# Attention output y formed in two halves of 512 tokens per image instead of four quarters of 256

**Profile.** The page is one execution under the profiler, slowest core; times in us unless marked ns, Lnnn a source line. Parts: engine busy times, 40 slices in busy tenths (PEclk is TensorE's granted clock), DMA queues, the critical chain, the costliest instruction groups (busy, mean ns, idle before and its releaser), DMA issues.

```text
span 1497.5 us, 30697 instructions
## 1 busy us (share of the span) xinstructions
PE 1383.0 (92%) x9148; PEld 823.6 (55%) x9148; DVE 1324.6 (88%) x2202; ACT 1187.4 (79%) x1740; POOL 439.2 (29%) x395
## 2 busy tenths in 40 slices
PE   5999999999999999999999999969999999999920
PEld 2666666666666666666666665544444444444410
DVE  5888899889988998899889999868888888999976
ACT  5888888888888888888888877736777776888866
POOL 4444345434543454345434544210000000000000
PEclk9999999999999999999999999989999999999965
DMA  6988888888888888898888899968999997677789
GB/s 202 192 205 204 210 217 210 205 212 213 210 203 210 217 210 205 209 217 208 204 206 222 208 229 213 228 156 302 332 331 319 333 332 295 220 255 260 260 314 387
DMA packets 656453, 358.08 MB, mean 239 GB/s; under 512 B 605600, under 2 KB 606496, under 8 KB 656160
## 3 DMA queue, kind: packets, MB, share of 16 engines
q1 hardware_dynamic: 656416, 357.63, 87.3%
HBM read 122.69 MB, written 83.89 MB: 138 GB/s over the span
## 4 chain that ended last, share of the span: by engine, by line
PE 84%; DVE 7%; DMA 3%; issue 3%; ACT 2%; POOL 0%; SPq 0%; DVEq 0%; ACTq 0%
PE psum L1097 22%; PE psum L1011 20%; PE psum L937 14%; PE psum L939 13%; PE psum L938 13%; DMA out<-zb 2%; PE psum L983 2%; DVE p L710 1%; DVE p L706 1%; DMA pT<-p 1%; ACT zb L620 1%; DVE zb L928 1%; ACT p L521 0%; ACT raw L598 0%; DVE zb L855 0%
## 5 line engine op out<-in xcount | busy, mean ns | idle before, releaser
L706 DVE TENSOR_SCALAR_CACHE_REDUCE p<-psum 128x1024 f32<-128x1024 f32 x256 | 312.5, 1221 | 78.2 <-PE psum L1011 78.0
L1011 PE MATMUL psum<-tp 128*128 128x512 f16 x1536 | 373.3, 379 | 4.1 <-POOL tp L460 4.1
L710 DVE SCALAR_TENSOR_TENSOR p<-p,rden 128x1024 bf16<-128x1024 f32 x256 | 362.6, 1416 | 4.3 <-ACT p L521 3.8
L545 ACT ACTIVATE p<-psum,shift 128x1024 f32<-128x1024 f32 x256 | 285.0, 1113 | 87.3 <-DVE p L706 86.7
L521 ACT ACTIVATE p<-p,rden 128x1024 f16<-128x1024 f32 x256 | 293.9, 1148 | 71.1 <-DVE rden L689 69.8
L937 PE MATMUL psum<-pT,g 128*128 128x256 f16 x1024 | 279.0, 272 | 22.6 <-issue 21.0
L939 PE MATMUL psum<-pT,g 128*128 128x256 f16 x1024 | 279.0, 273 | 0.0
L938 PE MATMUL psum<-pT,g 128*128 128x256 bf16 x1024 | 279.0, 272 | 0.0
L1011 PEld LDWEIGHTS psum<-tp 128*128 128x128 f16 x1536 | 147.5, 98 | 162.7 <-POOL tp L460 4.3
L474 POOL TENSOR_TENSOR y<-y 128x256 f16<-128x256 f32 x128 | 97.5, 762 | 449.4 <-DVE y L720 449.4
L468 POOL TENSOR_TENSOR x<-x 128x512 bf16<-128x512 f32 x126 | 194.3, 1542 | 23.5 <-ACT x L541 23.5
(11 more groups left out here) (133 smaller groups left out, 2271.6 us busy)
## 6 DMA issues: line engine op xcount, KB each, us to landing
xb<-x SPq DMA_DIRECT2D x32, 1024.0 KB, 8.2
z_scratch<-zb SPq DMA_DIRECT2D x32, 1024.0 KB, 10.1
out<-zb SPq DMA_DIRECT2D x64, 512.0 KB, 3.0
x<-x SPq DMA_DIRECT2D x31, 1024.0 KB, 5.9
xb<-z_scratch SPq DMA_DIRECT2D x44, 512.0 KB, 4.8
y_scratch<-y SPq DMA_DIRECT2D x32, 512.0 KB, 2.9
yb<-y_scratch SPq DMA_DIRECT2D x32, 512.0 KB, 5.3
words<-z_scratch SPq DMA_DIRECT2D x17, 512.0 KB, 5.5
```

Of the source, the lines that this page charges most:

```text
L545: eng.activation(p32[:, t % 2], S[t % 2].rearrange("p a n -> p (a n)"), ACT.Exp, bias=shift[:, t % 2:t % 2 + 1], scale=SCORE_F, accum_out= ...
L706: eng.tensor_scalar(p32[:, t % 2], S[t % 2].rearrange("p a n -> p (a n)"), -SCORE_F, None, ALU.mult, ALU.min, accum_out=shift[:, t % 2:t % ...
L710: eng.scalar_tensor_tensor(p16_lo[:, nt % RING], p32[:, nt % 2], rden[:, nt % 2:nt % 2 + 1], p16[:, nt % RING, 0], op0=ALU.mult, op1=ALU.s ...
L1011: last = eng.matmul(S[t % 2][:, h], tp16[:, par, 0, stat, rows], tp16[:, par, 1, mov, h * HALF:(h + 1) * HALF], start=(stat == 0 and mov = ...
```

**Starting point.**

| what | value |
|---|---|
| time, median of 3 (lowest to highest) | 1502.41 us (1499.96 to 1504.44) |
| the profiled execution: its time, its span | 1499.28 us, 1497.5 us |
| PE busy, share of the span | 1383.0 us, 92% |
| DVE busy | 1324.6 us, 88% |
| ACT busy | 1187.4 us, 79% |
| POOL busy | 439.2 us, 29% |
| chain of waits, PE's share; DVE's; DMA's | 84%; 7%; 3% |
| DMA `pT<-p` in that chain | 1% |
| y matmuls, 128x256, three lines | 1024 each, 272 to 273 ns |
| y move out of PSUM, 128x256, ACT, 400 us of the first stage | 53 times, 456 ns |
| y record and cast, 128x256, DVE, the same stretch | 53 times each, 419 and 276 ns |
| y low part, 128x256, POOL | 128 times, 762 ns |
| store of y, 512 KB | 32 times, 2.9 us to landing |

**Task.**

```python
# x: (32, 256, 32, 32) fp32; per image xf is 256 channels x 1024 tokens, IC = 128
g_x     = conv1x1(xf, Wg, bg).transpose(0, 2, 1)
theta_x = conv1x1(xf, Wth, bth).transpose(0, 2, 1)
phi_x   = conv1x1(xf, Wph, bph)
f       = jnp.einsum('bnc,bcm->bnm', theta_x, phi_x)      # 1024 x 1024 scores
p       = jax.nn.softmax(f, axis=-1)
y       = jnp.einsum('bnm,bmc->bnc', p, g_x)              # the part that changes
wy      = conv1x1(y.transpose(0, 2, 1), Ww, bw)
z       = batch_norm(wy, gamma, beta) + x                 # statistics over all images
# layer 1: sign(z), 3x3 convolution with binarized weights, batch norm, + z
```

**Modification.** y is formed in halves of 512 tokens, a quarter of a half in each step, over steps 6 and 7 of the image's own turn and 0 and 1 of the next (first half) and 2 to 5 of the next (second half). Moves, casts, statistics and low parts follow in halves. The transposition of y for the Gram matrix goes from step 0 to step 1, and the store of y from step 6 of the turn before to the same step 1, behind it. The second half of the last image is formed in two quarters at once. The second `y32` buffer lies in the weights' staging tile.

```diff
-NQ = 4
+NQ = 2
-        y32 = sb("y32", [P, 2, QW], fp32, pa)
+        y32 = [sb("y32", [P, QW], fp32, pa), wst.ap().rearrange("p a k i -> p (a k i)")[:, 0:QW]]
-        YB = [psum[:, 4, 0:QW], psum[:, 5, 0:QW]]
+        YB = [psum[:, 4, :], psum[:, 5, :]]
-        Y_EVAC = {0: (-1, 1), 2: (-1, 2), 4: (-1, 3), 6: (0, 0)}
-        Y_RUN = {0: (-1, 2), 2: (-1, 3), 4: (0, 0), 6: (0, 1)}
+        Y_EVAC = {2: (-1, 0), 6: (-1, 1)}
+        Y_RUN = {6: (0, 0, 0), 7: (0, 0, 1), 0: (-1, 0, 2), 1: (-1, 0, 3),
+                 2: (-1, 1, 0), 3: (-1, 1, 1), 4: (-1, 1, 2), 5: (-1, 1, 3)}
...
-                        wait_alone(eng, y_done, NQ * (bt - 1) + nt // 2 + 1)
+                        wait_alone(eng, y_done, NQ * (bt - 1) + nt // 4 + 1)
                         eng.dma_start_transpose(
                             pT[:, :, nt * P:(nt + 1) * P],
...
-                    if t == 0 and in_batch(b - 2):
+                    if t == 1 and in_batch(b - 2):
                         transpose_y(b - 2, par)
+                        eng.dma_start(y_dram[b - 2], y16[:, par]).then_inc(y_stored, 16)
...
-                    if t == 6 and in_batch(b - 1):
-                        wait_alone(eng, yl_ready, NQ * b)
-                        eng.dma_start(y_dram[b - 1], y16[:, 1 - par]).then_inc(y_stored, 16)
...
-            def y_part(b, par, q, second):
-                n = NQ * b + q
-                if not second:
-                    eng.wait_ge(pT_ready[2 * q], 16 * (b + 1))
-                    eng.wait_ge(pT_ready[2 * q + 1], 16 * (b + 1))
+            def y_part(b, par, h, part):
+                n = NQ * b + h
+                if part == 0:
+                    for t in range(4 * h, 4 * h + 4):
+                        eng.wait_ge(pT_ready[t], 16 * (b + 1))
                     eng.wait_ge(gl_ready, 2 * (b + 1))
                     wait_count(eng, y32_ready, n - 1)
-                cols = slice(q * QW, (q + 1) * QW)
-                for m in range(4 * second, 4 * second + 4):
-                    last = three(YB[q % 2], lambda a: g16[:, par, a, m], lambda a: pT_part[a][:, m, cols],
-                                 m == 0, m == NT - 1)
-                if second:
+                for m in range(2 * part, 2 * part + 2):
+                    last = three(YB[h], lambda a: g16[:, par, a, m],
+                                 lambda a: pT_part[a][:, m, h * HALF:(h + 1) * HALF], m == 0, m == NT - 1)
+                if part == 3:
                     last.then_inc(y_done, 1)
+
+            def y_last_half(par):
+                eng.wait_ge(y32_ready, NQ * B - 2)
+                for q in range(2):
+                    for t in (4 + 2 * q, 5 + 2 * q):
+                        eng.wait_ge(pT_ready[t], 16 * B)
+                    for m in range(NT):
+                        last = three(YB[1][:, q * N // 4:(q + 1) * N // 4], lambda a: g16[:, par, a, m],
+                                     lambda a: pT_part[a][:, m, (2 + q) * N // 4:(3 + q) * N // 4], m == 0, m == NT - 1)
+                    if q == 0:
+                        eng.wait_ge(exp_done, NT * B)
+                        wy_again(0, 0, 0)
+                last.then_inc(y_done, 1)
```

More of the change, by code:

```diff
@@ L145, in build @@
         alpha_g = sb("alpha_g", [P, KT], fp32)
-        stats_y = sb("stats_y", [P, B * NQ, 6], fp32)
+        stats_y = sb("stats_y", [P, B * 4, 6], fp32)
         mean_y = sb("mean_y", [P, 2], fp32)
@@ L362, in turn @@
                             p16[:, nt % RING].rearrange("p a n -> p (a n)")).then_inc(pT_ready[nt], 16)
-                    if t == 0 and in_batch(b - 2):
+                    if t == 1 and in_batch(b - 2):
                         transpose_y(b - 2, par)
+                        eng.dma_start(y_dram[b - 2], y16[:, par]).then_inc(y_stored, 16)
                     if isinstance(b, int) and (b, t) == (B, 6):
                         transpose_y(B - 1, 1 - par)
-                    if t == 6 and in_batch(b - 1):
-                        wait_alone(eng, yl_ready, NQ * b)
-                        eng.dma_start(y_dram[b - 1], y16[:, 1 - par]).then_inc(y_stored, 16)
+                        eng.dma_start(y_dram[B - 1], y16[:, 1 - par]).then_inc(y_stored, 16)
                     if t == 2 and in_batch(b + 3, 2):
@@ L473, in turn @@
                         eng.wait_ge(yh_ready, NQ * (b + db) + q + 1)
-                        eng.tensor_tensor(y16[:, yp, 1, cols], y32[:, q % 2], y16[:, yp, 0, cols],
+                        eng.tensor_tensor(y16[:, yp, 1, cols], y32[q % 2][:, :], y16[:, yp, 0, cols],
                                           ALU.subtract).then_inc(yl_ready, 1)
@@ L529, in turn @@
                         wait_count(eng, yl_ready, count - 1)
-                        eng.activation(y32[:, q % 2], YB[q % 2], ACT.Identity, bias=y_shift[:, 1:2],
+                        eng.activation(y32[q % 2][:, :], YB[q % 2], ACT.Identity, bias=y_shift[:, 1:2],
                                        scale=Y_F).then_inc(y32_ready, 1)
@@ L715, in turn @@
                         eng.wait_ge(y32_ready, NQ * (b + db) + q + 1)
-                        eng.bn_stats(stats_y[:, NQ * (b + db) + q], y32[:, q % 2])
+                        eng.bn_stats(stats_y[:, NQ * (b + db) + q], y32[q % 2][:, :])
                         if q == 0:
@@ L719, in turn @@
                             wait_count(eng, y_stored, 16 * (b - 1))
-                        eng.tensor_copy(y16[:, (par + db) % 2, 0, q * QW:(q + 1) * QW], y32[:, q % 2]).then_inc(yh_ready, 1)
+                        eng.tensor_copy(y16[:, (par + db) % 2, 0, q * QW:(q + 1) * QW], y32[q % 2][:, :]).then_inc(yh_ready, 1)
                     if t == (6 if isinstance(b, int) and b == B else 7) and in_batch(b - 2):
@@ L748, in _ @@
             eng.wait_ge(yh_ready, NQ * B)
-            eng.bn_aggr(mean_y[:, :], stats_y[:, :, :].rearrange("p a s -> p (a s)")).then_inc(mean_ready, 1)
+            eng.bn_aggr(mean_y[:, :], stats_y[:, 0:B * NQ, :].rearrange("p a s -> p (a s)")).then_inc(mean_ready, 1)
             f = lambda i: fold[:, 0, :, i]
@@ L999, in turn @@
                     if isinstance(b, int) and (b, t) == (B, 2):
-                        eng.wait_ge(exp_done, NT * B)
-                        wy_again(0, 0, 0)
+                        y_last_half(1)
                     if isinstance(b, int) and (b, t) == (B, 4):
@@ L1014, in turn @@
                         last.then_inc(s_done, 1)
-                    db, q = Y_RUN[t - t % 2]
-                    if in_batch(b + db):
-                        y_part(b + db, (par + db) % 2, q, t % 2)
+                    db, h, part = Y_RUN[t]
+                    if in_batch(b + db) and not (isinstance(b, int) and b == B and t >= 2):
+                        y_part(b + db, (par + db) % 2, h, part)
                     if t == 0 and in_batch(b):
```

**Forecast.** TensorE was taken as the first stage's bound; half as many y matmuls save about 0.1 us a turn, 3 us over 32 images, and most of the queue's delay is made up: 1499 us, range 1486 to 1520.

**Effect.** New time over old: 1.0861, so slower.

The changed kernel took 1632.66 us (median of 4 runs, 1624.56 to 1634.36); beside it the kernel before took 1501.18 us. The ratio is 1.0861, with a 95% interval of 1.0836 to 1.0887: 131 us slower, where 3 us faster was forecast. The profiled execution has a span of 1632.2 us.

What follows compares the result with a forecast made beforehand.

Steps and rivals of the forecast that it cites:

- TensorE is the bound: First stage: TensorE busy 30.07 of a 30.30 us turn, at the full clock; the change takes no column away.
- Half as many matmuls pay 0.01 us a step: y matmuls: halving their number saves 0.01 to 0.015 us a step, about 0.1 us a turn, 3 us over 32 images.
- ScalarE, VectorE and GpSimd save work off the path: Moves, records, casts, low parts: some 0.5 us an image each on ScalarE and VectorE, mostly idle time; 0 to 6 us allowed.
- The blocks that y waits for are needed in the same steps: y's waits: block 3 still needed in step 6, block 7 in step 2, so no wait tightens by itself.
- The queue is about 3 us later before the load of x: DMA queue: y's transposition (1.62 us) and some 2 us of store ahead of the second block make it about 3 us later.
- I expect most of it to be made up before block 3 is needed: DMA queue after the load of x: most of the about 3 us delay is recovered before block 3 is needed.
- The way to the other side: First stage: backlog reaches block 3 or VectorE's store wait delays it; TensorE stands about 1 us a turn, giving 1532 us.
- the term just named: DMA queue: the forecast delay of about 3 us before the load of x.

**Why the prediction was wrong.**

The forecast was 1499 us (1486 to 1520) with the likeliest outcome a gain of 3 us; measured were 1632.66 us against 1501.18.

The main cause: the change also moved the transposition of y from step 0, and the store of y from step 6, to step 1, between block 0 and block 1 of the transposed scores and ahead of the load of x. Block 3, which y needs in step 6, is the one that comes late: in one turn of the changed kernel it is issued 14.56 us after block 0 instead of 11.86, and TensorE waits for it in every turn, 3.2 us on average. With y in halves but the two transfers back in their old places the kernel took 1509.77 us; with y in quarters and only the transfers moved, 1576.3 us. With both transfers left in step 1 but the load of x, which stood between blocks 1 and 2, moved behind block 4, it took 1511.75 us: block 3 is late by all that stands ahead of it. So the order of the queue costs 75 us by itself and the halves 8; the remaining 48 of the 131 us come only when both meet. With quarters TensorE has two shorter waits (1.16 and 1.51 us in one turn) and keeps its clock; with halves it has one long wait and loses it.

What the move of the two transfers adds to the halves, 123 us, splits into two parts. With most of the wait filled by 12 matmuls whose result is dropped, and the blocks left as late as in the changed kernel, the kernel took 1583.22 us. The 73 us that this is over 1509.77 are the late block itself (32.59 us a turn against 29.99, over some 30 turns). The other 49 us, the same that come only when both meet, are TensorE's clock: behind one such wait the granted clock averages 0.59 over 3.67 us. The Trainium skill, page "TensorE: Matmul & The Clock Gate", section "HAM oscillation — how this bites in real kernels", describes this: a wait for a DMA in each tile of a loop lets the clock fall, and every tile pays for it anew. The traces here agree: 23 such waits from 100 to 900 us, and a granted clock of 0.94 to 0.95 over that time.

Point by point:

- TensorE is the bound, and the change takes no column from it: right of the kernel before, which is busy for 30.07 us in a stretch of 30.30 (a turn is a little shorter, 29.84 us). It stopped being so: after the change the chain of waits has PE at 50%, the issuing queue at 22% and DMA at 11%.
- Half as many matmuls pay 0.01 us a step, 3 us in all: the distances were read rightly; six of 512 columns still start 0.216 us apart at the full clock. The Trainium skill, same page, section "Wait — 56ns, not 53.3ns?", gives about 2.5 ns for each matmul over its columns at the full clock. The rows agree, 0.1092 us for 256 columns against 0.1067 at 2.4 GHz. The gain was not seen: with both transfers in their old places the halves were 8 us slower, not 3 faster.
- ScalarE, VectorE and GpSimd save work off the path, worth 0 to 6 us: from 37 to 937 us ScalarE was busy for 757 us before and 741 us with halves and both transfers in their old places. No gain came of it.
- The blocks that y waits for are needed in the same steps, so no wait of TensorE tightens by itself: true, and beside the point, as the blocks themselves came later.
- "The queue is about 3 us later before the load of x", and then "I expect most of it to be made up before block 3 is needed": this second step is the one that failed. Before the load of x the queue was 2.2 us later (the load is issued 7.65 us behind block 0 instead of 5.42). Nothing of it was made up: from the load's issue to block 3's it took 6.91 us instead of 6.44. The kernel before does show a gap of 1.34 us in the queue behind the load's issue, but it was no slack. The next block's issue ends with the landing of the load, wherever it starts: 5.83 us behind the load's issue before and 6.50 us after the change, and block 3 followed 0.61 and 0.41 us later. Nor was there slack at the other end. In the kernel before block 3 was issued at 730.49 and used at 734.24, 3.75 us later, the median time to landing being 3.7, and TensorE waited 0.23 us ahead of the same y one turn earlier.
- The way to the other side: the backlog reaches block 3, or VectorE's wait for the store delays it, and TensorE stands for 1 us a turn, 1532 us. The backlog was the right mechanism, priced at a third of its size: TensorE stood for 3.2 us. It was priced at 1 us with no row behind it, where the term just named gave 3; and the clock was left out, though it took another 49 us. VectorE's wait played no part: three waits for a store from 37 to 937 us, 1.2 us in all.

What the 8 us of the halves are was not isolated. With halves and both transfers in their old places the first Gram product starts at 109.72 us instead of 106.63, so 3 us are gone in the start of the pipeline, where the granted clock from 0 to 37 us is 0.95 instead of 1.00. The turns around 710 us are 0.15 us longer (29.99 against 29.84), which would be 4 to 5 us over 30 turns, for a reason that no run took apart.

**What to carry to other kernels.**

A queue that carries blocks on a schedule is a resource like an engine. Before a transfer is moved in it, find the block that a consumer waits for next, measure from its issue to its use against its time to landing, and count everything that the move puts ahead of it. Count a plain transfer with its time to landing where a transposition stands right behind it, and do not take a gap behind its issue for slack. If the slack is nil, the whole of it is lost, once in every turn. Price a new wait of TensorE twice, for itself and for the matmuls behind it at the lower clock, and look whether one long wait can be two short ones. Where a change moves two things at once, here the width of y and the place of its transfers, cost them apart.

**What the runs showed of the hardware.**

- An issue of a transposition holds SP's queue for 1.6 us in the median behind another transposition. Behind a load of 1 MB it holds the queue until that load has all but landed: in all eight kernels, in 200 turns from 100 to 900 us, it ended 0.06 to 0.38 us ahead of the load's landing, whether it was issued 0.65 us behind the load (5.63 us long in the median of the changed kernel) or 2.17 us behind it (3.14 us, halves with both transfers in their old places). Behind the store of 512 KB in step 1 it ended within 0.4 us of the store's landing at 3.3 us. The issues of the load and the store themselves take 0.4 us. This is read from the rows; no run was made for it alone.
- Transfers moved ahead of a block cost little alone and much together: 33 us for the transposition in step 1, 30 us for the store, 123 us for both. The turn that the queue sets accounts for 73 us of that; the rest is the clock.
- From 100 to 900 us the granted clock fell behind every one of the 23 waits of the changed kernel, 2.7 to 5.1 us each. With four quarters and the same order of the queue it stayed at 1.00 in the stretch from 337 to 637 us, with waits of 1.16 and 1.51 us in one turn. With the transposition alone in step 1 it stayed at 1.00 behind a wait of 1.41 us and was 0.69 over the 5.4 us behind one of 2.54 us. Filling most of the wait with 2.75 us of matmuls whose result is dropped kept it at 1.00 and made the kernel 49 us faster.
